# Four graph-attention layers on one core: layer 2's GpSimd subtraction waits for layer 0's VectorE dots, and the queues of all engines are reordered

**Profile.** One profiled execution on the slowest core, in us unless ns is written; L12 is line 12 of the kernel. 1 busy time (PEld: TensorE's weight loads), 2 busy tenths in 40 slices (PEclk: granted clock), 3 DMA queues, 4 the chain that ended last, 5 costly groups with the idle time before them and its releaser, 6 DMA issues.

```text
span 3302.5 us, 55578 instructions
## 1 busy us (share of the span) xinstructions
PE 3194.0 (97%) x17312; PEld 2624.6 (79%) x17312; DVE 2768.2 (84%) x8429; ACT 2512.0 (76%) x6552; POOL 1662.8 (50%) x2967
## 2 busy tenths in 40 slices
PE   3899999999999999999999999999999999999997
PEld 2688888888888888888888888888888888888886
DVE  6788888888888888888888888888888888888885
ACT  3677777777777777777777777777777777777774
POOL 5455455455545545545545545554554554554552
PEclk7999999999999999999999999999999999999998
DMA  3000000000000000000000000000000000000000
GB/s 126 26 23 26 23 27 26 23 26 26 23 26 23 26 26 23 26 26 23 26 23 26 26 23 26 25 23 27 23 26 27 23 26 27 22 26 23 26 19 17
DMA packets 60070, 88.90 MB, mean 27 GB/s; under 512 B 6624, under 2 KB 23136, under 8 KB 59776
## 3 DMA queue, kind: packets, MB, share of 16 engines
q1 hardware_dynamic: 59776, 85.35, 8.1%
HBM read 51.77 MB, written 33.55 MB: 26 GB/s over the span
## 4 chain that ended last, share of the span: by engine, by line
PE 80%; DVE 8%; ACT 6%; issue 4%; POOL 1%; DMA 0%; DVEq 0%; SPq 0%; ACTq 0%
PE ps_bank L476 17%; PE ps_bank L478 17%; PE ps_bank L477 17%; PE ps_bank L680 4%; PE ps_bank L601 4%; PE ps_bank L669 3%; PE ps_bank L612 3%; DVE sb_junk_b L1376 3%; ACT sb_h L790 3%; DVE sb_junk_a L1372 3%; PE ps_bank L497 2%; PE ps_bank L491 2%; PE ps_bank L490 2%; PE ps_bank L492 2%; PE ps_bank L660 2%
## 5 line engine op out<-in xcount | busy, mean ns | idle before, releaser
L1076 POOL TENSOR_TENSOR sb_val_lo<-sb_h,sb_val_hi 128x512 fp32r<-128x512 f32 x128 | 164.6, 1286 | 540.9 <-ACT sb_val_hi L793 540.9
L476 PE MATMUL ps_bank<-sb_w_hi,sb_hT_hi 128*128 128x512 f32 x1024 | 421.5, 412 | 0.0
L476 PE MATMUL ps_bank<-sb_w_hi,sb_mix_hi 128*128 128x512 f32 x1024 | 417.1, 407 | 2.0 <-DVE sb_mix_lo L1211 1.5
L478 PE MATMUL ps_bank<-sb_w_hi,sb_mix_lo 128*128 128x512 f32 x1024 | 406.4, 397 | 0.0
L477 PE MATMUL ps_bank<-sb_w_lo,sb_mix_hi 128*128 128x512 f32 x1024 | 404.9, 395 | 0.0
L478 PE MATMUL ps_bank<-sb_w_hi,sb_hT_lo 128*128 128x512 f32 x1024 | 404.9, 395 | 0.0
L477 PE MATMUL ps_bank<-sb_w_lo,sb_hT_hi 128*128 128x512 f32 x1024 | 403.4, 394 | 0.0
L1092 POOL TENSOR_TENSOR sb_h<-sb_x,sb_h 128x512 f32<-128x512 f32 x128 | 164.5, 1285 | 281.0 <-ACT sb_h L853 281.0
L1088 POOL TENSOR_TENSOR sb_sc<-sb_sc,sb_rc 128x512 f32<-128x512 f32 x128 | 133.4, 1042 | 331.1 <-DVE sb_rc L1172 331.1
L897 ACT ACTIVATE sb_h<-ps_bank 128x512 f32<-128x512 f32 x128 | 76.5, 598 | 248.0 <-PE ps_bank L478 248.0
L476 PE MATMUL ps_bank<-sb_w_hi,sb_h_hi_b 128*128 128x512 f32 x512 | 234.8, 459 | 0.0
(11 more groups left out here) (246 smaller groups left out, 10698.9 us busy)
## 6 DMA issues: line engine op xcount, KB each, us to landing
sb_x<-in_x SPq DMA_DIRECT2D x128, 256.0 KB, 2.6
out<-sb_x SPq DMA_DIRECT2D x128, 256.0 KB, 2.0
sb_adj_i<-in_adj SPq DMA_DIRECT2D x128, 64.0 KB, 2.0
sb_x<-in_w SPq DMA_DIRECT2D x3, 1024.0 KB, 5.7
sb_sc<-in_w SPq DMA_DIRECT2D x3, 256.0 KB, 6.2
sb_att<-in_w SPq DMA_DIRECT2D x3, 256.0 KB, 6.7
sb_val3a<-in_w SPq DMA_DIRECT2D x3, 256.0 KB, 5.9
sb_val3b<-in_w SPq DMA_DIRECT2D x3, 256.0 KB, 6.1
```

The lines of the kernel that those rows point to most:

```text
L476: pe.matmul(dst[:], a, wh[:, k, q * F:(q + 1) * F], start=(k == 0), stop=False)
L478: return pe.matmul(dst[:], b, wh[:, k, q * F:(q + 1) * F], start=False, stop=(k == n - 1))
L1076: pool.tensor_tensor(val_lo2[:], h2[:], val_hi2[:].bitcast(F32), ALU.subtract).then_inc(val2_lo_done, 1)
```

**Starting point.**

- time, median of 3 (range): 3303.39 us (3303.27 to 3304.97)
- profiled execution: own time, span: 3304.32 us, 3302.5 us
- busy: PE, weight loads, DVE, ACT, POOL: 97%, 79%, 84%, 76%, 50%
- granted TensorE clock, mean over the span: 0.988
- same product of two successive graphs, at 1608.11 and 1633.02 us: 24.91 us apart
- PE busy in 100 to 125 us, and in 125 to 150 us: 19.88 and 24.43 us of 25
- PE busy in 3200 to 3225 us, and in 3225 to 3250 us: 24.81 and 22.23 us of 25

**Reference program.**

```python
h = jnp.maximum(_layernorm(x), 0.0);  x = x + _L0_gnn_ref(h, W, a, adj)    # layer 0
h = jnp.maximum(_layernorm(x), 0.0);  x = x + _L1_gnn_ref(h, adj, W, a)    # layer 1
h = jnp.maximum(_layernorm(x), 0.0);  x = x + _L2_gnn_ref(h, adj, W_fc, W_attn)
h = jnp.maximum(_layernorm(x), 0.0);  x = x + _L3_gnn_ref(adj, h, W1, ..., W2, ...)
# each layer, in essence
Wh = h @ W
e  = leaky(Wh @ a1 [:, None] + Wh @ a2 [None, :])      # layer 0: softmax over axis 1
out = act(softmax(where(adj > 0, e, NEG)) @ Wh)        # layer 2 mixes h itself
```

**Change tried.** POOL's subtraction `val_lo2` of a graph waits until DVE has ended `dots0b` of the graph two behind it. On every engine the pieces stand in a new order and the turn begins at another piece, some pieces belong to another stage number, and the eight PSUM banks are shared out anew, with the waits that this needs. The same products, dots and activations are done. The core of the diff, with what stays around it:

```diff
-OLDEST = 7
+OLDEST = 6
...
+        ps_mixT1 = ps_y1 = ps_mix3a = bank("bank1")
+        ps_y0 = ps_z1 = ps_att2 = ps_y2 = ps_v0b = ps_vfc = bank("bank5")
+        ps_z0 = ps_mixT0 = ps_z2 = ps_hT3 = ps_rows3 = ps_z3 = ps_z4 = ps_v2a = bank("bank7")
...
         @block.gpsimd
-                if g2:
-                    pool.wait_ge(val2_hi_done, g2.count())
-                    pool.tensor_tensor(val_lo2[:], h2[:], val_hi2[:].bitcast(F32), ALU.subtract).then_inc(val2_lo_done, 1)
+                if g3:
+                    pool.wait_ge(val2_hi_done, g3.count())
+                    if g3.has_next(2):
+                        pool.wait_ge(dots0b_done, g3.count(back=-2))
+                    pool.tensor_tensor(val_lo2[:], h2[:], val_hi2[:].bitcast(F32), ALU.subtract).then_inc(val2_lo_done, 1)
...
         @block.tensor
-                if g0:
-                    pe.wait_ge(dots0b_done, g0.count())
-                    pe.transpose(ps_z0[:, 0:P], s0[:, g0.slot, 0:1].broadcast_to([P, P]), eye[:]).then_inc(z0_row_done, 1)
                 if g2:
                     pe.wait_ge(attn2_done, g2.count())
                     pe.transpose(ps_att2[:, 0:P], sc2[:], eye[:]).then_inc(att2_turn_done, 1)
+                if g0:
+                    pe.wait_ge(dots0b_done, g0.count())
+                    ...
+                    pe.transpose(ps_z0[:, 0:P], s0[:, g0.slot, 0:1].broadcast_to([P, P]), eye[:]).then_inc(z0_row_done, 1)
...
                 if g0:
                     pe.wait_ge(mixT0_lo_done, g0.count())
-                    if g0.has_past(3):
-                        pe.wait_ge(att3_copy_done, g0.count(back=3))
+                    if g0.has_past(2):
+                        pe.wait_ge(x3_sum_done, g0.count(back=2))
                     product(ps_y0, mix_hi0, mix_lo0, 0, w_hi[0], w_lo[0], 0, 0, 4)
...
                 if g3:
-                    if g3.has_next(3):
-                        pe.wait_ge(y0_done, g3.count(back=-3))
+                    pe.wait_ge(val3a_bias_done, g3.count())
+                    if g3.has_next(2):
+                        pe.wait_ge(x2_sum_done, g3.count(back=-2))
                     for f in range(C):
                         mm = pe.matmul(ps_mix3a[:, f * P:(f + 1) * P], val3a[:, f * P:(f + 1) * P], att3[:, 0 + f // 2, :], start=True, stop=True)
```

More of the change, by code:

```diff
@@ L357, in _, with turn @@
         def _(sp):
-            def turn(g0, g1, g2, g3, g4, g5, g6, g7):
+            def turn(g0, g1, g2, g3, g4, g5, g6):
+                if g0 and g0.first:
+                    sp.dma_start(eye[:], ident).then_inc(consts_loaded, 16)
+                if g0 and g0.first:
+                    sp.dma_start(x3[:], in_chunks(w0)).then_inc(w0_load_done, 16)
+                if g2 and g2.first:
+                    sp.dma_start(val3b[:], in_chunks(w3)[:, 2, 1 * F:2 * F]).then_inc(w3_loaded, 16)
+                if g2 and g2.first:
+                    sp.dma_start(a4_b[:].rearrange("p k n -> p (k n)"), in_all_partitions(ad3.rearrange("h f -> (h f)"), HF)).then_inc(rows3_loaded, 16)
+                if g5 and g5.first:
+                    sp.dma_start(bias3[:], in_all_partitions(b3, HF)).then_inc(b3_load_done, 16)
+                if g2 and g2.first:
+                    sp.wait_ge(v3_dots_done, 32)
+                    sp.wait_ge(pool_setup_done, 7)
+                    sp.dma_start(x3[:], in_chunks(w4)[:, 0:4, :]).then_inc(w4x_load_done, 16)
+                if g1 and g1.first:
+                    sp.dma_start(val3a[:], in_chunks(w1)[:, 0, :]).then_inc(w1_loaded, 16)
+                if g1 and g1.first:
+                    sp.dma_start(att3[:].rearrange("p h n -> p (h n)"), in_chunks(w1)[:, 3, :]).then_inc(w1_loaded, 16)
+                if g0:
+                    if g0.has_past(2):
+                        sp.wait_ge(x1_sum_done, g0.count(back=2))
+                    sp.dma_start(x0[:, g0.slot, :], g0.row(x)).then_inc(x_load_done[g0.slot], 16)
@@ L385, in turn @@
-                if g3 and g3.first:
+                    sp.dma_start(val3b[:], in_chunks(w4)[:, 5, :]).then_inc(w4_loaded, 16)
+                if g2 and g2.first:
                     sp.wait_ge(pool_setup_done, 10)
                     sp.dma_start(sc3[:].rearrange("p h n -> p (h n)"), in_chunks(w4)[:, 6, :]).then_inc(w4_loaded, 16)
[L389 to L392, removed]
@@ new lines, in turn @@
+                if g2 and g2.first:
+                    sp.dma_start(val3a[:], in_chunks(w4)[:, 4, :]).then_inc(w4_loaded, 16)
+                if g1 and g1.first:
+                    sp.dma_start(h3[0:O, :], wfc).then_inc(consts_loaded, 16)
+                if g1 and g1.first:
+                    sp.dma_start(bias3[:], in_all_partitions(as3.rearrange("h f -> (h f)"), HF)).then_inc(rows3_loaded, 16)
+                if g6:
+                    sp.wait_ge(out_sum_done, g6.count())
+                    sp.dma_start(g6.row(out), x3[:, g6.ring, :]).then_inc(out_store_done[g6.ring], 16)
@@ new lines, in turn @@
+                if g0:
+                    if g0.has_past(2):
+                        sp.wait_ge(mask_nat_done, g0.count(back=2))
+                    sp.dma_start(adj_i[:, g0.slot, :], g0.row(adj)).then_inc(adj_load_done[g0.slot], 16)
+                if g1 and g1.first:
+                    sp.wait_ge(pool_setup_done, 1)
+                    sp.wait_ge(v0_dots_done, 8)
+                    sp.dma_start(x3[:].rearrange("p c n -> p (c n)").rearrange("p (c n) -> p c n", n=HF), in_chunks(w3)[:, 0:2, :]).then_inc(w3x_load_done, 16)
@@ L423, in turn @@
[L423 to L433, removed]
@@ L435, in turn @@
-                if g1 and g1.first:
-                    sp.dma_start(bias4[:], in_all_partitions(b4, F)).then_inc(b4_load_done, 16)
+                if g0 and g0.first:
+                    sp.dma_start(a4_b[:], a1.rearrange("n x -> x n").broadcast_to([P, 2 * F])).then_inc(a1_load_done, 16)
+                if g0 and g0.first:
+                    sp.dma_start(sc3[:].rearrange("p h n -> p (h n)"), in_chunks(w1)[:, 2, :]).then_inc(w1_loaded, 16)
+                if g1 and g1.first:
+                    sp.wait_ge(pool_setup_done, 3)
+                    sp.wait_ge(v1_dots_done, 8)
+                    sp.dma_start(val3a[:], in_chunks(w3)[:, 2, 0 * F:1 * F]).then_inc(w3_loaded, 16)
@@ L454, in turn @@
+                if g2 and g2.first:
+                    sp.dma_start(att3[:].rearrange("p h n -> p (h n)"), in_chunks(w4)[:, 7, :]).then_inc(w4_loaded, 16)
                 if g4 and g4.first:
[L455 to L461, removed]
+                    sp.dma_start(a4_b[:, 0, :], in_all_partitions(as4.rearrange("h f -> (h f)"), F)).then_inc(rows4_loaded, 16)
@@ L499, in score_rows, with turn @@
                 return mm
-            def turn(g0, g1, g2, g3, g4, g5, g6, g7):
+            def turn(g0, g1, g2, g3, g4, g5, g6):
+                if g0 and g0.first:
+                    pe.wait_ge(v0_dots_done, 8)
+                    in_all_rows(ps_v0b, v_f[0], 1)
+                if g0 and g0.first:
+                    in_all_rows(ps_v0a, v_f[0], 0).then_inc(pe_setup_done, 1)
+                if g3:
+                    product(ps_prod3a, hT_hi3, hT_lo3, 0, w_hi[3], w_lo[3], 0, 0, C)
+                if g3:
+                    product(ps_prod3a, hT_hi3, hT_lo3, 1, w_hi[3], w_lo[3], 1, 0, C)
+                if g3:
+                    product(ps_prod3b, hT_hi3, hT_lo3, 0, w_hi[3], w_lo[3], 0, 1, C)
+                if g5:
+                    pe.wait_ge(att4_lo_done, g5.count())
+                    mix(ps_y4, att_hi4, att_lo4, val_hi4, val_lo4).then_inc(mix4_done, 1)
+                if g3:
+                    pe.wait_ge(d3_lo_done, g3.count())
+                    pe.wait_ge(s3_spread_done, g3.count())
+                    pe.matmul(ps_z3[:], stat[:], mov[:].rearrange("p h n -> p (h n)"), start=True, stop=True).then_inc(z3_sum_done, 1)
+                if g3:
+                    product(ps_prod3a, hT_hi3, hT_lo3, 2, w_hi[3], w_lo[3], 2, 0, C)
                 if g0 and g0.first:
@@ L593, in turn @@
                     mix(ps_y2, att_hi2, att_lo2, val_hi2, val_lo2).then_inc(mix2_done, 1)
-                if g0 and g0.first:
-                    in_all_rows(ps_v1a, v_f[1], 0)
                 if g1:
@@ L605, in turn @@
                     product(ps_prod3b, hT_hi3, hT_lo3, 3, w_hi[3], w_lo[3], 3, 1, C).then_inc(prod3b_3_done, 1)
+                if g0 and g0.first:
+                    in_all_rows(ps_v1a, v_f[1], 0)
                 if g0:
                     pe.wait_ge(attn0_done, g0.count())
-                    if g0.has_past(3):
-                        pe.wait_ge(val3a_bias_done, g0.count(back=3))
                     for c in range(C):
@@ L632, in turn @@
                     product(ps_y1, mix_hi1, mix_lo1, 1, w_hi[1], w_lo[1], 1, 0, 4)
+                if g4:
+                    pe.wait_ge(dots4b_done, g4.count())
+                    if g4.has_next(4):
+                        pe.wait_ge(mixT0_lo_done, g4.count(back=-4))
```

(228 more changed lines are left out.)

553 lines of the change are left out of this document (193 added, 360 removed).

**Estimate beforehand.** PE was taken to set the pace, one graph in 24.91 us; winning 0.63 us a turn over some 127 turns gave 3303 - 80 = 3223, plus 5 us for small waits made 3228 us, between 3205 and 3275.

**Outcome.** New time over old: 0.9762, so faster.

| | before | after |
|---|---|---|
| time, median (range) | 3303.78 us (3303.27 to 3304.97) | 3225.32 us (3224.86 to 3226.34) |
| ratio, 95% interval | | 0.9762 (0.9746 to 0.9779) |
| profiled execution: own time, span | 3304.32, 3302.5 us | 3225.42, 3223.6 us |
| busy: PE, weight loads, DVE | 97%, 79%, 84% | 97%, 82%, 82% |
| mean granted clock | 0.988 | 0.990 |

What follows compares the result with a forecast made beforehand.

Steps and rivals of the forecast that it cites:

- TensorE sets the pace and loses 0.63 us a turn at one place, 80 us in all: Between two products around z0 and att2, 0.99 us instead of 0.26; some 0.63 us lost a turn, 80 us over 127 turns.
- The dot is slow because the subtraction overlaps it, and gets back 0.98 us: DVE's dots0b takes 1.67 us, its twin 0.69, beside POOL's 1.29 us subtraction; waiting gives DVE back about 0.98 us.
- The wait and the reciprocal's new place together make both transpositions ready in time: With subtraction after the dot and reciprocal ahead of it, z0 and att2 should be ready when PE arrives near 1607.35.
- ACT's scaling of layer 2's attention ends the loss: At z0 and att2, PE's 0.63 us stop ends with ACT's scaling, which waits for DVE's reciprocal behind dots0b.
- The later subtraction keeps half a microsecond of margin before the mix: POOL's subtraction ends near 1608.5, PE's mix of layer 2 comes near 1609.0; half a microsecond remains.
- 5 us for small waits that the new order brings: Other moved pieces and bank waits seem to have as much margin, but some small wait may return; 5 us added.

**Why the prediction came true, and which steps were off.**

The main cause of the measured gain is one collision that the new wait removes. GpSimd's subtraction of layer 2 ran across VectorE's second dot of layer 0, which took 1.67 us instead of 0.69; behind the dot stood a reciprocal, behind that ScalarE's scaling, and TensorE stopped 0.62 us a turn for what came late. With the wait alone put into the kernel before, all orders and PSUM banks as they were, the kernel took 3226.4 us, a ratio of 0.9752 (0.9736 to 0.9768), against 0.9762 (0.9746 to 0.9779) for the whole change. The two rows behind the dot in the kernel before, where the dot ended at 1607.45 us; the scaling stood idle 0.88 us for the reciprocal:

```profile
1607.38 0.15 DVE L1380 RECIPROCAL sb_rc<-sb_sm 128x1 f32<-128x1 f32 x1
```

```profile
1607.57 0.40 ACT L813 ACTIVATE sb_sc<-sb_sc,sb_rc 128x128 f32<-128x128 f32 x1 [0.88 <-DVE sb_rc L1380]
```

- *TensorE sets the pace and loses 0.63 us a turn at one place, 80 us in all.* Right. The place is where layer 0's score row (`z0`) and layer 2's attention (`att2`) are transposed one after the other. From the last product before them to the next product it took 0.99 us before and 0.37 after, 0.62 less. Over 104 and 107 turns of the middle the period was 24.92 us before and 24.28 after, 0.64 less, some 82 us over 128 graphs.
- *The dot is slow because the subtraction overlaps it, and gets back 0.98 us.* Right: its mean over some 40 turns fell from 1.670 to 0.674 us, and to 0.692 with the wait alone.
- *The wait and the reciprocal's new place together make both transpositions ready in time.* Too much credit to the second. With the wait alone the reciprocal still stands behind the dot, and TensorE loses nothing. The place matters only while the collision stays: with the reciprocal moved alone the kernel took 3253.9 us, 54 us less than before, for then only the transposition of layer 0's score row came late. The code lets it wait for the second dot, though it reads the first one's score; a wait for the first dot alone wasn't tried.
- *ACT's scaling of layer 2's attention ends the loss.* Half the story: with the scaling freed, 0.22 us a turn remained (0.59 us from product to product), ended by the dot.
- *The later subtraction keeps half a microsecond of margin before the mix.* Right: in one turn of the changed kernel it ended at 1619.65 us, and TensorE began the mix of layer 2 at 1620.22 without a wait.
- *5 us for small waits that the new order brings.* That term was wrong in place: the steady part has no wait of TensorE left. Some 3 us are lost in filling and draining instead: the span less 128 periods is 3302.5 - 128 × 24.92 = 112.7 us before and 3223.6 - 128 × 24.28 = 115.8 after. The same sum gives 3224.5 - 128 × 24.30 = 114.1 with the wait alone in the old order, and 3276.4 - 128 × 24.72 = 112.2 with the new order without the wait. So the loss seems to hang on the wait and not on the new order alone; what causes it stays open. That a loss of nearly the size of this term stood in another place is luck.

The new order by itself is worth little. With all orders and banks of the change but without the wait the kernel took 3279.5 us, 28 us less than before and 26 more than with the one moved reciprocal. The traces show why. GpSimd's subtraction started as far ahead of TensorE's last product in both of these kernels (1.52 and 1.50 us), but in the new order VectorE came to its first dot 0.33 us later (1.74 us ahead of that product instead of 2.07). So the subtraction ran into the first dot as well and took 1.61 us instead of 1.30. The second dot ended 0.55 us behind it, 0.30 us later against that product, and TensorE lost 0.41 us a turn waiting for it, against 0.22.

**What to carry to other kernels.**

When one of several like instructions takes far longer than its twins, look at what GpSimd does in that stretch before touching the order: here the two dots stood side by side, 0.69 and 1.67 us, and one wait on GpSimd gave as much as that wait and the reordering of five queues together. Price such a slow instruction not by its own excess but by the stop that it causes on the bounding engine (0.98 against 0.62 us), and measure that stop from start to start of matmuls, since the idle column showed 0.19 us of it. A wait added to an engine that has slack costs the steady turns nothing as long as its own consumer still finds the result ready; here 0.57 us were left.

**What the runs showed of the hardware.**

In these traces the dot and the subtraction block each other until the one that came first is through; they don't share. In the three kernels with the collision the dot ended about 0.55 us after the subtraction, whether it had started 0.17, 0.41 or 0.71 us behind the subtraction's start: 1606.90 and 1607.45 us before, 1608.65 and 1609.19 with the reciprocal moved, 1619.40 and 1619.95 in the new order without the wait. In the last of these the subtraction also started 0.22 us after the first dot and took 1.61 us, on the mean of 40 turns, against 1.29 in the other kernels, so the one that comes second pays. The Trainium skill's page "SBUF — State Buffer", section "SBUF: two separate sides", states that VectorE with two SBUF inputs and GpSimd reading SBUF take a shared port pair as an exclusive lock, whichever starts first; the trace agrees. The same page of the Trainium skill, section "Who interferes with whom", states that a VectorE instruction with at most one SBUF input, outside the modes that use both port pairs, does not contend with GpSimd; the trace agrees. In the changed kernel a VectorE subtraction with one SBUF and one PSUM input took 0.69 us beside a running 1.27 us GpSimd sum, and an addition with such inputs in the kernel before took 0.67 us (at 1610.70) with GpSimd idle:

```profile
1606.66 0.69 DVE L1188 TENSOR_TENSOR sb_hT_lo<-ps_bank,sb_hT_hi 128x512 fp32r<-128x512 f32 x1 [0.54 <-ACT sb_hT_hi L747]
```

```profile
1606.22 1.27 POOL L1072 TENSOR_TENSOR sb_x<-sb_x,sb_h 128x512 f32<-128x512 f32 x1 [0.82 <-ACT sb_h L743]
```
